# Experts over chosen slots: outputs scattered from SBUF by 32-row products, hidden layer over four banks

**Trace summary.** How to read it: one execution, slowest core, us unless ns; L and a number is a source line. 1 busy time by engine, 2 the same in 40 slices (tenths; PEclk the granted TensorE clock), 3 DMA queues, 4 the chain that set the end, 5 groups by cost and what they waited for, 6 DMA issues and landing times.

```text
span 665.4 us, 13279 instructions
## 1 busy us (share of the span) xinstructions
PE 487.7 (73%) x3199; PEld 347.0 (52%) x3200; DVE 411.4 (62%) x1438; ACT 306.5 (46%) x1106; POOL 187.5 (28%) x270
## 2 busy tenths in 40 slices
PE   0476888887887872179999999937486558888884
PEld 0144564554554651135655655512386547877874
DVE  3645976988878756736666666649476346445550
ACT  0154885777767751223443443423552234444431
POOL 2000005163362445625555555520230000000000
PEclk9989998998998975569999999975595579999997
DMA  7890111120101010212222222134000002334333
GB/s 208 282 335 35 48 49 33 48 80 18 62 32 55 24 34 28 70 44 66 67 64 64 71 64 64 56 116 153 0 1 1 0 0 65 92 98 113 92 80 95
DMA packets 56061, 48.33 MB, mean 73 GB/s; under 512 B 6496, under 2 KB 48608, under 8 KB 55904
## 3 DMA queue, kind: packets, MB, share of 16 engines
q1 hardware_dynamic: 51680, 39.01, 20.8%
q0 software_dynamic: 4352, 8.99, 3.9%
HBM read 32.17 MB, written 15.80 MB: 72 GB/s over the span
## 4 chain that ended last, share of the span: by engine, by line
PE 41%; DVE 6%; issue 4%; ACT 4%; POOL 3%; DMA 2%; SPq 0%; DVEq 0%; ACTq 0%; POOLq 0%
PE pb L504 12%; PE pb L649 5%; PE pb L518 4%; PE pb L633 4%; PE pb L621 2%; PE pb L658 2%; POOL sent_rows L961 2%; PE pb L511 2%; PE pb L595 2%; PE pb L566 2%; PE pb L314 1%; PE pb L492 1%; PE pb L580 1%; PE pb L581 1%; DVE P L1597 1%
## 5 line engine op out<-in xcount | busy, mean ns | idle before, releaser
L709 ACT ACTIVATE P<-pb,nm 128x128 f32<-128x128 f32 x256 | 91.0, 413 | 26.9 <-DVE nm L1123 26.9
L504 PE MATMUL pb<-W12T,xtT 128*128 x144 | 83.2, 661 | 10.5 <-DVE gl L1437 8.1
L990 POOL DMA_INDIRECT done_rows<-yt,row_to x72 | 70.8, 983 | 34.9 <-issue 34.9
L961 POOL DMA_INDIRECT sent_rows<-xr_out,slot_now x64 | 63.3, 989 | 20.4 <-issue 20.3
L818 ACT ACTIVATE sig<-pb 128x256 f32<-128x256 f32 x72 | 27.6, 383 | 87.0 <-PE pb L504 87.0
L709 ACT ACTIVATION_READ_ACCUMULATOR P<-pb,nm 128x1 f32 x256 | 65.0, 254 | 0.0
L1435 DVE TENSOR_TENSOR gl<-sig,pb 128x256 f32<-128x256 f32 x72 | 30.3, 421 | 52.7 <-ACT sig L818 52.7
L1120 DVE TENSOR_REDUCE mx<-pb 128x4 f32<-128x512 f32 x64 | 41.1, 684 | 17.7 <-PE pb L370 17.5
L1597 DVE TENSOR_TENSOR P<-Kq,pb 128x512 f32<-128x512 f32 x32 | 22.0, 688 | 46.0 <-ACT Kq L921 45.2
L518 PE MATMUL pb<-W3T,glT 128*128 x288 | 44.1, 276 | 0.1
L335 PE MATMUL pb<-ctxT,WkT 128*128 128x512 f32 x32 | 22.7, 848 | 27.1 <-DVE lift L1066 24.1
(11 more groups left out here) (242 smaller groups left out, 1134.6 us busy)
## 6 DMA issues: line engine op xcount, KB each, us to landing
xt<-sent_rows SPq DMA_DIRECT2D x72, 65.0 KB
ctxT<-in_ctxT SPq DMA_DIRECT2D x8, 512.0 KB, 3.7
ctx<-in_ctx SPq DMA_DIRECT2D x1, 4096.0 KB, 20.5
Kq<-done_rows SPq DMA_DIRECT2D x8, 512.0 KB, 4.0
turned_rows<-V SPq DMA_DIRECT2D x32, 128.0 KB, 2.3
PT<-turned_rows SPq DMA_DIRECT2D x16, 256.0 KB, 3.2
mask_rows<-in_mask_rows SPq DMA_DIRECT2D x8, 256.0 KB, 3.8
W12T<-in_W12T SPq DMA_DIRECT2D x1, 2048.0 KB, 9.8
```

What stands on the lines that cost most here:

```text
L504: mm(flat[2 + at % 2], xtT[:, at % 2, :], W12T[:, ds(e, 1), :, :].rearrange("p a m h -> p (a m h)"), start=True, stop=True).then_inc(Z["h_ ...
L709: last = do(P[:, b % 2, h, :], pb[2 * (b % 2) + h // 4][:, h % 4, :], ACT.Exp, bias=nm[:, b % 2, h:h + 1], scale=HEAD_DIM ** -0.5, accum_o ...
L961: pool.indirect_dma_start(sent_rows, bass.IndirectOffsetOnAxis(ap=slot_now[:, k * GB + b:k * GB + b + 1], axis=0), xr_out[:, k, b, :], Non ...
L990: pool.indirect_dma_start(done_rows, bass.IndirectOffsetOnAxis(ap=row_to[:, at:at + 1], axis=0), yt[:, at % RING, :], None).then_inc(Z[f"y ...
```

**Timings so far.**

| | us |
|---|---|
| time, median of 3 (lowest to highest) | 669.46 (667.97 to 670.04) |
| profiled execution: its own time, its span | 667.42, 665.4 |
| busy in the span: PE, PEld, DVE, ACT, POOL | 487.7, 347.0, 411.4, 306.5, 187.5 |
| window 560 to 580: PE, DVE, ACT busy, granted clock | 17.39, 12.23, 8.11 of 20.00, clock 1.00 |
| window 640 to 666: PE, DVE, ACT busy, granted clock | 14.59, 5.47, 5.64 of 26.00, clock 0.85 |
| L633 (hidden), L649 (output), L658 (scatter) on PE, busy | 32.8, 32.0, 17.3 |

**Task.**

```python
def _L1_ffn_ref(x, choice_w, w1, w2):
    B, S, D = x.shape                                   # 32, 128, 128
    k = S * 2 // E                                      # 32 tokens for each of E = 8 experts
    probs = jax.nn.softmax(jnp.einsum('bsd,ed->bse', x, choice_w), axis=-1)
    G, I = jax.lax.top_k(jnp.swapaxes(probs, -1, -2), k)
    x_in = jnp.take_along_axis(x[:, None, :, :], I[..., None], axis=2)
    h = jax.nn.silu(jnp.einsum('bekd,edf->bekf', x_in, w1))
    x_mlp = jnp.einsum('bekf,efd->bekd', h, w2)
    out = jnp.zeros_like(x).at[b_idx, I].add(G[..., None] * x_mlp)
    return out
```

**Change tried.**

`Y` stays in SBUF: the DMAs to `turned_rows` and back are gone, and with them the semaphores `Y_out` and `Yr_in`. `ohg` is laid out by expert, with (batch, slot) in each block's columns, so that its transposes have the same rows as `Y`. The scatter is 32 matmuls (64 records) in place of 8 (16 records): for each expert and batch a product of 32 rows, batch b from rows 32b to 32b+31 into a bank of its own (`upper[:, b, 0, :]`), accumulated over the 8 experts. The hidden layer's four steps use banks 2, 3, 0 and 1. Within a group TensorE's order becomes hidden, gates' transposes, output layer, gather of the next group, scatter of this group. VectorE makes the gate-weighted matrix of the next group behind its one-hot matrix.

```diff
-        ohgT = over(PT[:, 0, :, :], "p (b i) t -> p b i t", i=2)
+        ohgT = PT[:, 0, :, :]
...
-        pb = [... psum_tensor(f"pb{n}", [128, 4, 128], F32) for n in range(8)]
+        pb = [... psum_tensor(f"pb{n}", [128, 4, 128], F32) for n in range(4)]
+        upper = stack.enter_context(nc.psum_tensor("upper", [128, 4, 4, 128], F32))
+        pb += [upper[:, n, :, :] for n in range(4)]
...
-            def lay_out(g):        # SyncE: Y -> turned_rows (4 DMAs), turned_rows -> Yr (2 DMAs)
-                ...
+            with sp.Fori(0, NG) as g:
+                store_out(g)
...
             def hidden(g, j):
                 if j == 0:
                     pe.wait_ge(Z["xin_sb"], 2 * (g + 1))
-                if j >= 2:
-                    pe.wait_ge(Z["h_done"], 4 * g + j - 1)
+                    pe.wait_ge(Z["ohgT_sb"], 2 * g)
                 for e in (2 * j, 2 * j + 1):
                     for c in range(2):
-                        last = mm(pb[2 + j % 2][:, 2 * (e % 2) + c, :], w1[:, e, c * 128:(c + 1) * 128],
+                        last = mm(pb[(j + 2) % 4][:, 2 * (e % 2) + c, :], w1[:, e, c * 128:(c + 1) * 128],
                                   xin[:, e, :, :].rearrange("p b k -> p (b k)"), start=True, stop=True)
...
             def turn_gates(g, i):
                 pe.wait_ge(Z["ohg_done"], g + 1)
-                pe.wait_ge(Z["ohgT_sb"], 2 * g + i)
+                pe.wait_ge(Z["h_done"], 4 * g + i + 1)
                 for n in range(4):
-                    last = tr(pb[4][:, n, :], ohg[:, 2 * i + n // 2, n % 2, :], ident[:])
+                    last = tr(pb[2 + i][:, n, :], ohg[:, 4 * i + n, :], ident[:])
...
             def outward(g, i):
-                pe.wait_ge(Z["Y_sb"], 2 * g + i)
+                pe.wait_ge(Z["x_upd"], 2 * NG + g)
                 pe.wait_ge(Z["h_done"], 4 * g + 2 * i + 2)
...
             def scatter(g):
-                pe.wait_ge(Z["Yr_in"], 16 * 2 * (g + 1))
+                pe.wait_ge(Z["Y_sb"], 2 * (g + 1))
                 pe.wait_ge(Z["ohgT_sb"], 2 * (g + 1))
-                pe.wait_ge(Z["x_upd"], 2 * NG + g)
-                for b in range(GB):
-                    for i in range(2):
-                        last = mm(pb[5][:, b, :], ohgT[:, b, i, :], Yr[:, i, b, :], start=(i == 0), stop=(i == 1))
+                for e in range(E1):
+                    for b in range(GB):
+                        rows = slice(K1 * b, K1 * b + K1)
+                        last = mm(upper[:, b, 0, :], ohgT[rows, e, :], Y[rows, e, :], start=(e == 0), stop=(e == E1 - 1))
                 last.then_inc(Z["sc_ps"], 1)
 
-            def experts(g, before, following):
+            def experts(g, following):
                 for j in range(4):
                     hidden(g, j)
+                turn_gates(g, 0); turn_gates(g, 1)
                 outward(g, 0); outward(g, 1)
-                if before:
-                    scatter(g - 1)
-                turn_gates(g, 0)
                 if following:
+                    pe.wait_ge(Z["h_done"], 4 * g + 4)
                     gather(g + 1)
-                turn_gates(g, 1)
+                scatter(g)
...
             def experts(g, following):        # ScalarE
                 ...
+                gates_T(g, 0); gates_T(g, 1)
                 outward(g, 0); outward(g, 1)
-                gates_T(g, 0)
                 if following:
                     gathered(g + 1)
-                gates_T(g, 1)
...
             def scattered(g):                 # VectorE
                 dve.wait_ge(Z["sc_ps"], g + 1)
                 tokens = xs[:, ds(g * GB, GB), :]
-                tt(tokens, pb[5][:, :, :], tokens, ALU.add).then_inc(Z["x_upd"], 1)
+                tt(tokens, upper[:, :, 0, :], tokens, ALU.add).then_inc(Z["x_upd"], 1)
...
-                gates_of(g)
                 if following:
-                    slots_of(g + 1)
-                if before:
-                    scattered(g - 1)
+                    slots_of(g + 1); gates_of(g + 1)
+                scattered(g)
```

More of the change, by code:

```diff
@@ L160, in build @@
         xin = over(V[:, 1, :, :], "p h (b k) -> p h b k", b=GB)
-        ohg = over(V[:, 2, :, :], "p (b i) n -> p b i n", i=2)
+        ohg = V[:, 2, :, :]
         Y = V[:, 3, :, :]
-        ohgT = over(PT[:, 0, :, :], "p (b i) t -> p b i t", i=2)
+        ohgT = PT[:, 0, :, :]
         lnTs = (lnT, lnTo)
@@ L167, in build @@
         xns = (xn, P[:, 0, 0:GB, :])
-        Yr = over(PT[:, 1, :, :], "p (i b) d -> p i b d", i=2)
         hT = over(P[:, :, :, :].rearrange("p a h s -> p (a h s)"), "p (e c n) -> p e c n", e=E1, c=2)
@@ L174, in build @@
         GmTs = over(V[:, :, :, :], "p b h d -> p (b h) d")
-        pb = [stack.enter_context(nc.psum_tensor(f"pb{n}", [128, 4, 128], F32)) for n in range(8)]
+        pb = [stack.enter_context(nc.psum_tensor(f"pb{n}", [128, 4, 128], F32)) for n in range(4)]
+        upper = stack.enter_context(nc.psum_tensor("upper", [128, 4, 4, 128], F32))
+        pb += [upper[:, n, :, :] for n in range(4)]
         flat = [p[:, :, :].rearrange("p a b -> p (a b)") for p in pb]
@@ L191, in build @@
             pT_ps pT_sb m8_done work_done chosen_done rank_done slot1 slotT_ps slot_sb
-            oh_done ohg_done xin_ps xin_sb hid_ps sig1_done h_done Y_ps Y_sb Y_out Yr_in ohgT_ps ohgT_sb sc_ps""".split()
+            oh_done ohg_done xin_ps xin_sb hid_ps sig1_done h_done Y_ps Y_sb ohgT_ps ohgT_sb sc_ps""".split()
         names += [f"{n}{i}" for n in ("xt_in", "yt_out") for i in range(RING)]
@@ L198, in build @@
         done_rows = nc.dram_tensor("done_rows", (SPARE + 2 * B * S, D), F32).ap()
-        turned_rows = nc.dram_tensor("turned_rows", (B, E1, K1, D), F32).ap()
         block = stack.enter_context(nc.Block())
@@ L277, in store_out @@
                              xs[:, ds(g * GB, GB), :]).then_inc(Z["out_done"], 16)
-            def lay_out(g):
-                for b in range(GB):
[L282 to L286, removed]
-                for i in range(2):
[L288 to L295, removed]
+            with sp.Fori(0, NG) as g:
+                store_out(g)
             sp.wait_ge(Z["out_done"], 16 * NG)
@@ L652, in scatter @@
             def scatter(g):
-                pe.wait_ge(Z["Yr_in"], 16 * 2 * (g + 1))
+                pe.wait_ge(Z["Y_sb"], 2 * (g + 1))
                 pe.wait_ge(Z["ohgT_sb"], 2 * (g + 1))
-                pe.wait_ge(Z["x_upd"], 2 * NG + g)
-                for b in range(GB):
-                    for i in range(2):
-                        last = mm(pb[5][:, b, :], ohgT[:, b, i, :], Yr[:, i, b, :], start=(i == 0), stop=(i == 1))
+                for e in range(E1):
+                    for b in range(GB):
+                        rows = slice(K1 * b, K1 * b + K1)
+                        last = mm(upper[:, b, 0, :], ohgT[rows, e, :], Y[rows, e, :], start=(e == 0), stop=(e == E1 - 1))
                 last.then_inc(Z["sc_ps"], 1)
-            def experts(g, before, following):
+            def experts(g, following):
                 for j in range(4):
                     hidden(g, j)
+                turn_gates(g, 0); turn_gates(g, 1)
                 outward(g, 0); outward(g, 1)
-                if before:
-                    scatter(g - 1)
-                turn_gates(g, 0)
                 if following:
+                    pe.wait_ge(Z["h_done"], 4 * g + 4)
                     gather(g + 1)
-                turn_gates(g, 1)
+                scatter(g)
             gather(0)
-            experts(0, False, True)
+            experts(0, True)
             with pe.Fori(1, NG - 1) as g:
-                experts(g, True, True)
-            experts(NG - 1, True, False)
-            scatter(NG - 1)
+                experts(g, True)
+            experts(NG - 1, False)
         @block.scalar
@@ L908, in outward @@
                 act.wait_ge(Z["Y_ps"], 2 * g + i + 1)
-                act.wait_ge(Z["Y_out"], 16 * GB * g)
+                act.wait_ge(Z["sc_ps"], g)
                 do(Y[:, 4 * i:4 * i + 4, :], pb[6 + i][:, :, :], ACT.Copy).then_inc(Z["Y_sb"], 1)
@@ L914, in gates_T @@
                 act.wait_ge(Z["sc_ps"], g)
-                do(ohgT[:, 2 * i:2 * i + 2, :, :].rearrange("p b i t -> p (b i) t"), pb[4][:, :, :], ACT.Copy).then_inc(Z["ohgT_sb"], 1)
+                do(ohgT[:, 4 * i:4 * i + 4, :], pb[2 + i][:, :, :], ACT.Copy).then_inc(Z["ohgT_sb"], 1)
             def experts(g, following):
@@ L920, in experts @@
                     act.wait_ge(Z["h_done"], 4 * g)
-                    do(sig1[:, j, :, :], pb[2 + j % 2][:, :, :], ACT.Sigmoid).then_inc(Z["sig1_done"], 1)
+                    do(sig1[:, j, :, :], pb[(j + 2) % 4][:, :, :], ACT.Sigmoid).then_inc(Z["sig1_done"], 1)
+                gates_T(g, 0); gates_T(g, 1)
                 outward(g, 0); outward(g, 1)
-                gates_T(g, 0)
                 if following:
                     gathered(g + 1)
-                gates_T(g, 1)
             gathered(0)
@@ L1583, in gates_of @@
```

(19 more changed lines are left out.)

**Predicted.** The prediction took TensorE to set the pace in the slots' stage: 669.5 us less 10 in the loop of groups and 9.7 in the tail gave 650. It forecast 651 us, 644 to 664 in 8 of 10 cases.

**Effect.** The edit saved 3.7% of the run time.

| | before | after |
|---|---|---|
| time, median of 4 (lowest to highest), us | 669.31 (667.97 to 670.04) | 645.31 (638.69 to 647.46) |
| ratio, with its 95% interval | | 0.9627 (0.9555 to 0.9699) |
| profiled execution: its own time, its span, us | 667.42, 665.4 | 644.58, 642.6 |
| first matmul of the first group's hidden layer to the end of the span, us | 665.4 - 543.32 = 122.1 | 642.6 - 544.27 = 98.3 |
| one group in the steady state, us | 14.09 | 11.94 |

The account below looks back on a forecast made before the run.

Parts of the forecast that it names:

- TensorE sets the pace in this stage: Slots' stage: a group of four batches takes 14.09 us, sixteen matmul records 1.89 us, and the rest is waits.
- Turning the gates behind the hidden layer hides the last sigmoid and product: Group's order: gates' transposes placed behind the hidden layer hide its last sigmoid and product; no size of its own.
- A group of 12.4 us after the change: Loop of groups: 7.6 + 2.7 + 2.1 = 12.4 us for one group, against 14.09 before.
- hidden and output layer: Within a group: both layers at 4 x 1.89 = 7.6 us, the hidden layer's 32 records without a stop.
- Gates and gather: Within a group: 4.86 us from scatter's start to next group, less scatter and wait, about 2.7 us.
- the scatter at 2.1: Within a group: 64 records of 32 rows on four overlapping row tiles take 2.1 us, against 1.89.
- The one-hot rows: Before the gather: VectorE's one-hot rows are ready shortly before the gather wants them; no time given.
- The saving in the loop: All groups: six and a half, as the first gains a scatter, at 1.7 us: 11 us less, taken as 10.
- A tail 9.7 us shorter: Last group's first matmul to the span's end: 15.3 us in place of 25.0, so 9.7 less.
- layers and gates: In the tail: hidden layer, output layer and gates of the last group take 8.6 us of 15.3.
- Four row tiles overlap: Scatter: four row tiles overlap like column tiles, so 64 records cost about 4 x 0.45 plus 0.3 us.
- The way to slower: Scatter: tiles don't overlap, 7.6 us each, 5.5 more in eight groups, 694 us; chance of slower 0.09.

**Why the prediction held, and where it was off.**

The time fell from 669.31 to 645.31 us; 651 with a range of 644 to 664 had been forecast, from a sum of 650, so that the result lies near the lower end of the range. The direction was right, and so were the mechanisms with one exception (the order of the gates' transposes); the saving in the loop of groups was sized too small.

- **The main cause of the 24 us: two waits of TensorE in every group, and a DMA round trip that stood open only at the end.** One was the hidden layer's, whose four steps shared two PSUM banks; the other was the output layer's second half, which waited for the copy of its first half to SBUF though it writes another bank. With four banks and that wait loosened, and nothing else changed, the kernel took 654.17 us, 14.0 less than the kernel before beside it, though Y (the output layer's result) still went through DRAM and the scatter was the old one. A group fell from 14.09 to 12.11 us, and in the full change to 11.94. With these two waits put back into the changed kernel it took 657.92 us, 10.3 less than before. In the traces the stage became 14.4 us shorter without the waits, 8.8 with Y on chip alone, and 23.8 with both.
- **TensorE sets the pace in this stage: right.** Each wait removed shortened the group, and none came back elsewhere: 0.87 us for the banks alone, 1.10 for the output layer's wait alone, 1.98 for both.
- **Turning the gates behind the hidden layer hides the last sigmoid and product: no gain from it.** With both waits gone and the old order of the transposes, the output layer already followed the hidden layer without a stop (573.53 in that trace, 32 records in one piece).
- **A group of 12.4 us after the change: too long, 11.94 measured.** Of the sum, hidden and output layer were put at 7.6 us and took 3.68 + 3.58 = 7.26; the pace of 1.89 us for sixteen records had been read just behind a wait, and in that trace of the kernel before sixteen records with none before them take 1.78 us (565.11 to 566.89). Gates and gather were put at 2.7 and took 2.69; the scatter at 2.1 and took 2.00. The one-hot rows, forecast to be ready shortly before the gather, were ready 0.57 us before it.
- **The saving in the loop, six and a half groups at 1.7 us each, 11 and taken as 10 us: the step that was off.** From the first group's first matmul to the last group's it was 640.43 - 543.32 = 97.1 us and is now 627.86 - 544.27 = 83.6: 13.5 us less. Six groups gave 2.15 each, and the first, which now holds a scatter it didn't have, still gave 0.6. So the count was about right (13.5 / 2.15 = 6.3), the saving of a group was too small by 0.45 us, and taking 10 for the product of 11 added to the error.
- **A tail 9.7 us shorter: nearly exact, 10.2.** Y on chip with both waits in place gave 8.5 of it, the loosened waits with Y through DRAM 1.7. Of the terms, layers and gates were put at 8.6 us and took 8.3, and the store was put at 2.7 and took 2.9. The wait for the DMA (5.07 us) and the half-pace scatter (3.68 against 2.07 us) are gone together.
- **Four row tiles overlap: right, and the largest risk in the change.** 64 records of 32 rows take 2.00 us. With all of them on one row tile, in the same order and banks, the scatter took 9.3 to 11.6 us and the kernel 722.7, in one run.
- **The way to slower, 694 us if the tiles don't overlap: too mild.** With all products on one row tile the serial scatter came to some 7.2 us when scaled to full clock, against the 7.6 forecast, but TensorE's granted clock was 0.53 to 0.79 in and right behind it. By estimate, eight scatters longer by 5.2 us are 42 of the 77 us that this kernel took more; the other 36 us come with the lower clock.

**What to carry to other kernels.**

Look first for waits on the bounding engine that are stricter than the hazard: a bank shared two ways where more are idle, and a semaphore count that includes the current round's event. Here two of them were worth more than the DMA round trip, whose latency was hidden in every group but the last; what is deferred by one step comes due at the end, and costs there in full, with TensorE at its lower clock on top. When a product is cut into row tiles, issue the tiles in turn: with a bank for each tile, the same work took 2.0 us in turn and 6.5 us or more tile by tile. No run here let tiles share a bank.

**What the runs showed of the hardware.**

- A busy TensorE can lose its clock. In a window of 11.0 us in which PE was busy for 11.0 us, all of it with products of 32 rows, one after another on the same row tile, the granted clock was 0.65, and the full-size matmuls behind it ran at 0.53; in the gates' transposes, the output layer and the gather behind those (596.1 to 602.3) it was 1.00 again. That kernel ran once; in each of its eight scatters the granted clock lay between 0.62 and 0.79. With four row tiles side by side it was 1.00 throughout. The Trainium skill says in TensorE: Matmul & The Clock Gate, Part 1, that the ratio of clock pulses let through is set by how busy the PE has been recently; the busy time shown by the profile was 100% here, so that column isn't enough to foresee the clock.
- A switch between whole-array matmuls and four row tiles cost little: from the start of the gather to that of the scatter it is 1.82 us, and 1.73 us from the gather to the whole-array records that follow it in the kernel before (567.33 to 569.06), so entering the row tiles cost about 0.1 us, though the weight loads stood still for 0.33 us. The scatter's 64 records and the switch back took 2.00 us from start to start.
